# Products of the probabilities with V, issued for two steps at a time

## The edit

In TensorE's loop, `weighted` no longer runs at every second half step for one step. It runs at every fourth for two steps, the older of which now comes two half steps later than before, the younger where it was. The other engines' programs, the buffers and the waits stay as they are.

```diff
                 for task in TASKS.get(half, []):
                     if task in JOB:
                         job(task)
-                if half % 2 == 0 and 0 <= half // 2 - 1 < STEPS:
+                if half % 4 == 0 and 0 <= half // 2 - 2 < STEPS:
+                    weighted(half // 2 - 2)
                     weighted(half // 2 - 1)
```

## The computation

```python
x = x + xattn0(ctx, ctx, layernorm(x))                 # softmax(q k / sqrt(128)) v, 16 heads
x = x + ffn0(layernorm(x))
x = x + xattn1(layernorm(x), ctx, ctx, mask)           # scores / sqrt(8), masked
x = x + ffn1(layernorm(x))                             # rounded activations and weights, conv of 3 taps, silu
# attention of either layer
energy = jnp.einsum('nqhd,nkhd->nhqk', q, k)
attn = softmax(energy * scale, axis=3)
out = jnp.einsum('nhql,nlhd->nqhd', attn, v) @ Wo.T + bo
# ffn0 takes 4 // 16 = 0 tokens per head, so its gathered part is empty and layernorm(.) * ln_g + ln_b is left
```

## Where the time went without the edit

| | before |
|---|---|
| time, median of 3 | 365.95 us |
| span of the profiled execution | 363.0 us |
| TensorE products busy | 301.5 us (83%) |
| VectorE busy | 264.8 us (73%) |
| ScalarE busy | 211.2 us (58%) |
| chain that ended last: TensorE / VectorE / ScalarE | 60% / 12% / 9% |
| `pv` products in that chain | 14% |

### One profiled run, no edit

The page is one execution under the profiler, slowest core; times in us unless marked ns, Lnnn a source line. Parts: engine busy times, 40 slices in busy tenths (PEclk is TensorE's granted clock), DMA queues, the critical chain, the costliest instruction groups (busy, mean ns, idle before and its releaser), DMA issues.

```text
span 363.0 us, 6935 instructions
## 1 busy us (share of the span) xinstructions
PE 301.5 (83%) x2328; PEld 147.7 (41%) x2370; DVE 264.8 (73%) x688; ACT 211.2 (58%) x457; POOL 99.8 (28%) x215
## 2 busy tenths in 40 slices
PE   2418699997999999999998978999999888988442
PEld 1303344353445544544453434544454434434231
DVE  3869677876777996686789697787658887643673
ACT  2202267665676677465666758475555866686543
POOL 8936206102621673043405000063301000100100
PEclk9999899999999999999999999999999999999755
DMA  7999941271242084115041500020450000000000
GB/s 214 244 215 120 275 70 67 68 121 27 89 87 90 3 218 103 45 48 128 3 103 56 122 0 2 16 90 0 102 91 0 3 0 3 15 3 2 0 13 16
DMA packets 24402, 26.08 MB, mean 72 GB/s; under 512 B 2864, under 2 KB 21680, under 8 KB 23600
## 3 DMA queue, kind: packets, MB, share of 16 engines
q1 hardware_dynamic: 24096, 25.51, 30.7%
q10 hardware_dynamic: 272, 0.13, 0.1%
HBM read 13.44 MB, written 9.96 MB: 64 GB/s over the span
## 4 chain that ended last, share of the span: by engine, by line
PE 60%; DVE 12%; ACT 9%; issue 7%; DMA 7%; SPq 2%; POOL 2%; another core or an unknown queue 0%; DVEq 0%; ACTq 0%
PE st L799 14%; PE pv L831 14%; PE sm L816 10%; PE st L796 7%; DMA qst<-q_scratch 4%; ACT probs L504 4%; DVE masked L623 3%; PE side L848 2%; DVE row_max L620 2%; PE side L860 1%; DMA ctx_sb<-ctxT 1%; PE side L876 1%; PE side L881 1%; PE side L917 1%; PE side L856 1%
## 5 line engine op out<-in xcount | busy, mean ns | idle before, releaser
L504 ACT ACTIVATE probs<-st 128x512 f32<-128x512 f32 x256 | 138.8, 591 | 8.6 <-PE st L799 8.2
L623 DVE CUSTOM_DVE_ANT_0 masked<-sm,mask_max 128x512 bf16<-128x512 f32 x128 | 86.5, 688 | 32.0 <-PE sm L816 24.7
L620 DVE TENSOR_REDUCE row_max<-sm 128x1 f32<-128x512 f32 x128 | 84.6, 687 | 32.9 <-PE sm L816 27.9
L799 PE MATMUL st<-qst,kst 128*128 128x256 bf16 x512 | 99.5, 276 | 8.9 <-ACT probs L504 3.8
L816 PE MATMUL sm<-kst,qst 128*128 128x512 bf16 x231 | 90.4, 392 | 10.7 <-DMA qst<-q_scratch 6.2
L831 PE MATMUL pv<-probs,vst 128*32 128x256 f32 x1024 | 81.8, 391 | 1.0
L799 PEld LDWEIGHTS st<-qst,kst 128*128 128x128 bf16 x512 | 42.7, 98 | 60.7 <-ACT probs L504 18.4
L796 PE MATMUL st<-mask_exp,id 128*128 128x512 bf16 x111 | 42.7, 385 | 3.2 <-ACT probs L504 2.7
L471 POOL CAST max_parts<-row_max 128x8 bf16<-128x8 f32 x32 | 6.4, 201 | 123.2 <-DVE row_max L623 89.9
L816 PEld LDWEIGHTS sm<-kst,qst 128*128 128x128 bf16 x256 | 25.1, 99 | 23.1 <-DVE row_max L620 9.2
L831 PEld LDWEIGHTS pv<-probs,vst 128*32 128x32 f32 x1024 | 20.1, 108 | 32.7 <-issue 22.4
(11 more groups left out here) (119 smaller groups left out, 348.1 us busy)
## 6 DMA issues: line engine op xcount, KB each, us to landing
kst<-k_scratch SPq DMA_DIRECT2D x16, 384.0 KB, 5.6
k_scratch<-k_parts SPq DMA_DIRECT2D x8, 384.0 KB, 2.7
qst<-q_scratch SPq DMA_DIRECT2D x16, 192.0 KB, 5.3
k_scratch<-k_parts SPq DMA_DIRECT2D x8, 256.0 KB, 3.0
q_scratch<-q_parts SPq DMA_DIRECT2D x8, 192.0 KB, 2.2
kst<-minus SPq DMA_DIRECT2D x8, 128.0 KB, 9.0
qst<-zeros SPq DMA_DIRECT2D x16, 64.0 KB, 6.6
k_scratch<-k_parts SPq DMA_DIRECT2D x8, 128.0 KB, 2.8
```

What stands on the lines that cost most here:

```text
L504: nc.scalar.activation(probs[step % NP][:, 2 * odd:2 * odd + 2, :], st[half % NST][:, :, :], ACT.Exp, scale=SCALES[layer]).then_inc(exp_do ...
L620: nc.vector.tensor_reduce(m_out, sm[count % 2][:, :], X, ALU.max).then_inc(max_taken, 1)
L623: nc.vector.tensor_tensor_reduce(masked[:, n % 2, :], sm[count % 2][:, :], mask_max[:, n // HG, :], 1.0, MASK_EXP, ALU.add, ALU.max, m_out ...
L799: ins = nc.tensor.matmul(st[n % NST][:, g, :], ks[:, h % 8, 128 * kt:128 * kt + 128], qs[:, h, :], start=layer == 0, stop=layer == 0 or g ...
```

## Timing with the edit

The kernel now needs 2.7% more time.

With pairs the kernel takes 375.73 us (median of 4 runs, 375.39 to 375.94) against 366.02 us before (median of 4 runs, 364.52 to 366.81): a ratio of 1.027, 95% interval 1.022 to 1.031. The profiled execution has a span of 374.1 us against 363.0.

What follows compares the result with a forecast made beforehand. The prediction took TensorE, busy 83% of the span, to bound the loop. From 366 us it took 8 us off for layer 1 and added 3 for layer 0: 361 us, between 354 and 369 us 8 times in 10.

Steps and rivals of the forecast that it cites:

- bringing two steps together saves 0.24 us of TensorE per pair: TensorE's loop: one change between full-width and 32-column products fewer saves 0.10 + 0.14 us, 15 us over 64 pairs.
- layer 1 would keep this gain, 8 us, and layer 0 lose 3 us: Both layers, 32 pairs each: layer 1 keeps 0.24 us per pair, -8 us; layer 0 comes to about +3 us.
- ScalarE would be no later: ScalarE's exponentials: not later, as the probabilities are used later, never sooner; no time was added for it.
- VectorE's maxima from two buffers would be throttled and then starved: Layer 0: maxima products throttled to 0.69 us each, then a gap of about 1.6 us idles VectorE; about +3 us together.
- The loss of 0.3 us per four half steps in layer 0: Layer 0: 3.4 us per four half steps against 3.08, before softening by TensorE's side work.
- The strongest way to the other side: VectorE idle in nearly every group: layer 0 loses 10 us, layer 1 gains some 4, 372 us; slower by over 1%: 0.17.

## Review

### Why the prediction was wrong

The forecast was 361 us, 1.4% faster; it came out at 375.73 us, 2.7% slower, outside the range.

**That bringing two steps together saves 0.24 us of TensorE per pair** was right. In layer 1 the pair takes 1.31 us from the product ahead of it to the one behind, where two single steps took 2 x 0.88, each less the usual 0.21: 1.10 in place of 1.34 us. Over the whole kernel, by the start times of TensorE's products, its time without waits fell by 14 us, against 15 us worked out.

**That layer 1 would keep this gain, 8 us, and layer 0 lose 3 us,** was wrong in both. The four blocks of layer 1 took 1.6 us longer (145.2 to 146.8 us), those of layer 0 7.9 us longer (139.4 to 147.3 us). In layer 1 the gain shows in a stretch without side work: 3.70 us per four half steps in place of 3.94.

**That ScalarE would be no later, since the probabilities are used later, never sooner,** is the step that failed. It looked only at who consumes the exponentials' results, not at what ScalarE has to do between two exponentials. The score tiles have three PSUM buffers, so each score product needs the exponential of the score tile three half steps before its own. Between those exponentials ScalarE, in its fixed order, evicts products of TensorE: the transposed maxima stand one half step behind the pair, and other side products in the half steps around it. It now waits for them behind a lump of 1.0 us in place of 0.57 us, idle, with filled score tiles at hand, and then the following exponentials are late. Before, the next step's products with V stood ahead of the score product that needs them and covered this. With pairs the next three half steps have no such filler. By the start times of TensorE's products, waits ahead of score products rose from 13 to 38 us, and 31 of the 38 stand in the third and fourth half steps behind a pair, where before there were 4. That is the main cause of the measured outcome: 14 us fewer on the products, 25 us more ahead of the scores.

How far it is shown: with the maxima transposes moved a whole step earlier, so that their eviction no longer waits behind the pair, those waits fell from 38 to 23 us, and the kernel took 371.18 us; the loss against the kernel before fell from 9.7 to 6.9 us, as part of the waiting came back ahead of other products. With every exponential from the fifth step on cut to half its elements the pair still cost 5.6 us (366.55 against 360.98), so the length of ScalarE's work is part of it and not all. With the transposes put right next to the pair the kernel took 366.73 us, but that gain is mostly their overlap with the products with V, and no proof of the cause. Moving the emptying of `pv` alone changed next to nothing (374.84 us). The rest of the waits ahead of the scores, at least 10 us more than before, stayed in every run with pairs; many of them stand behind other side evictions, but no run moved those. Which eviction each of them belongs to is read from the trace and is not shown by a run.

**That VectorE's maxima from two buffers would be throttled and then starved, for about 3 us,** was not what decided: with the maxima cut to half their keys the pair cost 10.5 us (370.83 against 360.32), much the same as the 9.7 with whole maxima, and from before to after waits ahead of the maxima products rose by only 2 us. The loss of 0.3 us per four half steps in layer 0 that was worked out from it is not shown by any run: layer 0 lost 7.9 us with whole maxima and 7.0 us with halved ones (137.0 to 144.0 us). Once the scores waited 15 us less (the run at 371.18 us), about 3 us came back ahead of the maxima products.

The strongest way to the other side had named 372 us, for VectorE's sake. The measured 375.73 us is nearer to it than to the forecast, by luck: the reason was another.

The Trainium skill, page "Perfetto Trace Analysis", section "Tensor Engine Instruction (MATMUL, LD_WEIGHTS)", calls ScalarE and VectorE strict first-in first-out. The trace agrees: no exponential ran in the 0.64 us ahead of the eviction at 184.94 us, with its score tile filled.

### What to carry to other kernels

When work of one engine is lumped, ask for every other engine with a fixed order what it has to take from the first one just behind the lump, and how many buffers lie between; a product that seems to cost a change of shape may be the filler that hides another engine's latency. Count the slack of the path that feeds the engine (here three score tiles against one exponential, one eviction and 1.0 us), not only the time at which its results are used. After taking away one wait, look at what stands next before adding up the gain: here 15 us less waiting ahead of the scores gave 3 to 5 us.

### What the runs showed of the hardware

Narrow products of different width can run together: two 128-row, 8-column transposes started within 0.01 us ahead of and 0.05 us behind the first of the 32-column products with V, and TensorE's next product started 1.07 us after them in place of 1.00 us. Between full-width products the same two cost about 0.3 us. With them placed next to the pair in all head groups, TensorE's time without waits fell by 9 us, and the kernel with pairs took 366.73 us in place of 375.73. With single steps the same placement (with `pv` emptied later) gained nothing: 365.21 us beside 363.86 before, as waits ahead of the scores rose from 13 to 20 us.

A second step's products with V in the same lump added 0.43 us, where a lump of one step held TensorE for 0.57 us and its products started 0.31 us after the one ahead, 0.10 us more than between full-width products.
